# Two orders changed in an eight-core transformer kernel: row-tiled maximum scores, and alternated exponentials and copies

### Which function is being tuned?

```python
# 1. first attention: 16 query heads of 64, 4 key/value heads, rotary, causal
q = rope(x @ Wq); k = rope(x @ Wk); v = x @ Wv            # k, v repeated over 4 heads
att = softmax(where(tril, q @ k.T / sqrt(64), -inf))
y = (att @ v) @ Wo
# 2. nine feed-forward experts (one shared, eight routed, top 2), gelu, 128 -> 512 -> 128
# 3. second attention: 16 heads of 8, no mask
q, k, v = x @ w_Q, x @ w_K, x @ w_V
y = softmax(q @ k.T / sqrt(8)) @ v
# 4. four feed-forward experts, top 2, gelu
```

### What was edited?

`c_max_scores` now gives TensorE only the head's own 32 rows of `qst` and `kst`; the two heads of a step lie on different groups of 32 rows. The values are the same, since the other rows of `kst` are zero. In the first attention, ScalarE's loop does the exponentials of the first head, the copy of the first head, the exponentials of the second head, and the copy of the second head, where it did both heads' exponentials and then both copies.

```diff
@@ c_max_scores (TensorE, second attention)
                 for s in range(2):
-                    last = pe.matmul(ps[:, 2 * (m % 2) + s, :], qst[:, n, i * P:i * P + P],
-                                     kst[:, 4 * n + 2 * pair + s, :], start=True, stop=True)
+                    rows = slice(32 * (2 * pair + s), 32 * (2 * pair + s) + 32)
+                    last = pe.matmul(ps[:, 2 * (m % 2) + s, :], qst[rows, n, i * P:i * P + P],
+                                     kst[rows, 4 * n + 2 * pair + s, :], start=True, stop=True)
                 last.then_inc(c_s1, 1)
@@ ScalarE, first attention
-            def a_softmax(n):
+            def a_softmax(n, tiles=range(2)):
                 act.wait_ge(a_nm, n + 1)
                 if n >= 3:
                     act.wait_ge(a_tr, 2 * (n - 2))
-                for s in range(2):
+                for s in tiles:
...
-            def a_transposed(n):
+            def a_transposed(n, tiles=range(2)):
                 width = 2 * P if n % 3 == 2 else T
                 if n >= 3:
                     act.wait_ge(a_y_ps, n - 2)
-                for s in range(2):
+                for s in tiles:
                     act.wait_ge(a_tr, 2 * n + s + 1)
...
             for n in range(UNITS + 1):
-                if n + 1 < UNITS:
-                    a_softmax(n + 1)
-                if n >= 1:
-                    a_transposed(n - 1)
+                for s in range(2):
+                    if n + 1 < UNITS:
+                        a_softmax(n + 1, (s,))
+                    if n >= 1:
+                        a_transposed(n - 1, (s,))
```

### What does the profiler show before the change?

How to read it: one execution, slowest core, us unless ns; L and a number is a source line. 1 busy time by engine, 2 the same in 40 slices (tenths; PEclk the granted TensorE clock), 3 DMA queues, 4 the chain that set the end, 5 groups by cost and what they waited for, 6 DMA issues and landing times.

```text
span 296.8 us, 4857 instructions; the slowest of 8 cores (295.4 to 296.8 us)
## 1 busy us (share of the span) xinstructions
PE 270.9 (91%) x1717; PEld 179.4 (60%) x1717; DVE 194.6 (66%) x437; ACT 183.0 (62%) x375; POOL 116.1 (39%) x105
## 2 busy tenths in 40 slices
PE   6897898898898886999999999998999999899993
PEld 2563675676676662877777784454555443398682
DVE  3645556656656638389777667798888842828865
ACT  2257756746756650799667851795676678079740
POOL 4689999999900004110003506994000000413001
PEclk9799999999999997999999999999999999999998
DMA  6435786910000190000000000000000000000001
GB/s 152 149 89 106 198 213 163 250 32 2 0 3 3 41 242 2 0 2 0 1 0 2 0 0 0 3 0 0 0 2 0 0 3 1 0 2 0 0 2 35
DMA packets 10316, 12.63 MB, mean 43 GB/s; under 512 B 2698, under 2 KB 5156, under 8 KB 10292
## 3 DMA queue, kind: packets, MB, share of 16 engines
q1 hardware_dynamic: 10164, 12.12, 15.8%
q0 software_dynamic: 32, 0.07, 0.3%
q10 hardware_dynamic: 96, 0.13, 0.2%
HBM read 9.43 MB, written 0.26 MB: 33 GB/s over the span
## 4 chain that ended last, share of the span: by engine, by line
PE 51%; DVE 6%; ACT 4%; issue 1%; POOL 0%; DVEq 0%
PE ps L562 9%; PE ps L563 8%; PE ps L564 8%; PE ps L889 6%; PE ps L900 5%; PE ps L863 4%; PE ps L551 3%; ACT kst L1134 3%; DVE st L1196 2%; PE ps L761 2%; DVE mv L1201 1%; DVE x L1243 1%; PE ps L875 1%; PE ps L915 1%; DVE mv L1205 1%
## 5 line engine op out<-in xcount | busy, mean ns | idle before, releaser
L419 POOL TENSOR_TENSOR rstd<-mv,neghalf 128x2 f32<-128x2 f32 x16 | 11.5, 720 | 117.6 <-DVE mv L1205 116.8
L1038 ACT ACTIVATE pb<-ps,nm 128x384 f32<-128x384 f32 (+2 forms) x64 | 33.3, 532 | 23.3 <-DVE nm L1288 23.3
L1288 DVE TENSOR_REDUCE nm<-ps 128x2 f32<-128x1024 f32 (+3 forms) x32 | 25.6, 822 | 30.4 <-PE ps L629 30.4
L1395 DVE TENSOR_TENSOR hidl<-hid,hidh 128x1024 fp32r<-128x1024 f32 x26 | 31.5, 1224 | 20.4 <-ACT hidh L1103 20.2
L1158 ACT ACTIVATE pt<-ps 128x512 f32<-128x512 f32 x64 | 34.3, 599 | 15.3 <-PE ps L889 15.1
L1506 DVE TENSOR_REDUCE nm<-ps 128x2 f32<-128x1024 f32 x32 | 38.0, 1219 | 7.3 <-PE ps L863 6.7
L551 PE MATMUL ps<-still 128*128 128x512 bf16 x91 | 27.5, 430 | 5.0 <-DVE mv L1205 3.2
L1048 ACT ACTIVATE ptt<-ps 128x512 f32<-128x512 f32 (+1 forms) x48 | 22.7, 533 | 10.1 <-PE ps L651 10.1
L1099 ACT ACTIVATE hid<-ps,f0b 128x512 f32<-128x512 f32 x36 | 23.3, 682 | 8.8 <-PE ps L564 8.7
L1103 ACT ACTIVATE hidh<-hid 128x1024 fp32r<-128x1024 f32 x26 | 27.6, 1063 | 0.8
L1318 DVE SCALAR_TENSOR_TENSOR yacc<-ps,rsum,yacc 128x128 f32<-128x128 f32 x60 | 18.8, 343 | 10.8 <-issue 4.5
(11 more groups left out here) (254 smaller groups left out, 599.5 us busy)
## 6 DMA issues: line engine op xcount, KB each, us to landing
f0w<-f0w SPq DMA_DIRECT2D x12, 256.0 KB, 4.7
f1w<-f1w SPq DMA_DIRECT2D x8, 256.0 KB, 6.8
q<-oab SPq DMA_DIRECT2D x30, 64.0 KB, 2.5
f0w_late<-f0w SPq DMA_DIRECT2D x6, 256.0 KB, 6.4
k<-oab SPq DMA_DIRECT2D x8, 64.0 KB, 2.0
wo<-wo SPq DMA_DIRECT2D x4, 128.0 KB, 3.4
x<-x SPq DMA_DIRECT2D x2, 128.0 KB, 2.4
wq<-wqa SPq DMA_DIRECT2D x1, 256.0 KB, 4.4
```

What stands on the lines that cost most here:

```text
L1038: act.activation(pb[:, n % 3, s, c], ps[:, s_bank(n, s), c], ACT.Exp, bias=nm[:, n % 4, k:k + 1], accum_out=sums[:, n % 8, k:k + 1]).then_ ...
L1288: last = dve.tensor_reduce(nm[:, n % 4, 2 * b:2 * b + 2], ps[:, banks, AT[i]:AT[i] + P * (i + 1)], AX_X, ALU.max, negate=True)
L1395: dve.tensor_tensor(hidl[:, e % 2, two, :], hid[:, e % 2, two, :], hidh[:, e % 2, two, :].bitcast(F32), ALU.subtract).then_inc(f_lo[k], 1)
```

### How long did it take before?

| what | us |
|---|---|
| time, median of 3 runs | 300.38 (299.83 to 301.99) |
| profiled execution's own time | 298.64 |
| its span on the slowest core | 296.8 |
| TensorE (PE) busy | 270.9 (91%) |
| VectorE (DVE) busy | 194.6 (66%) |
| ScalarE (ACT) busy | 183.0 (62%) |
| second attention's maximum scores, L863, 64 matmuls | 19.8 |
| second attention's row maxima, L1506, 32 reductions | 38.0 |
| first attention's copies, L1048, 48 | 22.7 |
| idle of TensorE before the output products, L680 | 7.5, of it 6.6 ended by ACT `ptt` |

### Faster or slower?

Slower: a run takes 0.53% more time than it did.

| | before | after |
|---|---|---|
| time, median of 20 runs | 300.4 us | 301.69 us (300.58 to 303.41) |
| ratio to before, 95% interval | | 1.0053 (1.0032 to 1.0073) |
| span of the profiled execution, slowest core | 296.8 | 299.3 |
| mean granted clock of TensorE, median core of each die | 0.986, 0.990 | 0.951, 0.950 |
| TensorE busy | 270.9 | 274.9 |

The kernel became slower by half a per cent. On core 3 the first attention gives 2.8 us, and the second takes 4.2 us back (1.8 + 2.4 us); the rest is 0.6 us shorter, and the span grows from 296.8 to 297.6 us. Executions or cores that stood at a granted clock near 0.81, as the kernel before and every variant of it can, are left out of the ratios and the spans (318.14 and 332.36 us of the 20 runs before are taken for such); the others are called undisturbed.

A forecast was written before the change was run, and what follows sets the result against it. It took waits between TensorE and ScalarE to bound both attentions. From 300.4 us it took 0.7 us for the second attention and 2.9 us for the first, giving 296.8 us, range 294.9 to 299.4 us.

The forecast's parts named there:

- Opening of the second attention: Second attention, steps before the first exponential scores: they wait for ScalarE's key copies and keep their length.
- the last few maximum scores before the first exponential round: Second attention, where nothing of ScalarE is awaited: five pairs at most keep a gain of 0.1 to 0.2 us each.
- The prediction's terms for the second attention: 0 to 0.05 us for each of some ten rounds plus the last pairs' gain; sum given as 0.5 to 1 us.
- Steady rounds of the second attention: Second attention: time taken from maximum scores returns as a wait for ScalarE's bank; gain 0 to 0.05 us a round.
- First attention: Once in three units, an earlier first copy starts weighted values 0.45 us sooner, eight groups; 2.5 to 3.5 us gained.
- The way to the other side that was named: First attention, where ScalarE's copy waits for transposes: second head's exponentials wait too, 0.5 us per group, about 301 us.

The follow-up runs named there:

- the alternation alone: Kernel after the change with maximum scores on 128 rows again, only ScalarE's new order in the first attention kept: median span 293.2 us, 2.6 us under the kernel before.

### Why was the prediction wrong?

It forecast 296.8 us (294.9 to 299.4), and 301.69 us came.

**The cause.** With the row-tiled maximum scores the opening of the second attention gave TensorE less work, and the clock granted to TensorE fell there from 1.00 to 0.50 for some 10 to 20 us. ScalarE's key copies and VectorE's maxima pace the opening, so TensorE doesn't move on when its matmuls get shorter. Four maximum scores take 0.43 us where they took 0.93, so the opening's 22 need about 2.75 us less, an estimate (11 pairs at a half of 0.50 us). On core 3 everything that TensorE did from about 192.5 to 209.6 us took twice as long: 16.2 against 14.5 us with the alternation alone up to the first exponential scores, and 48.0 against 45.5 us from there to the last, 4.2 us in all. With the 128 rows put back in the eleven opening steps alone, the kernel took 296.31 us against 299.14 before (ratio 0.9896) and the mean clock was 0.98 or more on all 32 core executions. Of the 160 core executions of the changed kernel, 159 had a mean clock under 0.98, with a median span of 298.5 us, and the one that kept 0.983 took 293.2 us. Filling the time again, with the 32 rows kept, also brought the clock back: added warm matmuls (matmuls on an unused tile) on 18 of 20 core executions, each opening pair given twice on 65 of 80.

**What stays open** is what in the shorter work the clock follows. Idle time as the trace counts it is not enough: one core of the changed kernel lost the clock with TensorE busy 3.84 us of 4, a core of the kernel before kept it with 3.70 us of 4, and with the alternation alone a core kept it through a stretch busy 1.49 us of 2. Time at work and rows at work changed together in all of these runs but the one that gave the pairs twice, and that one still changed the array work.

**Opening of the second attention: wrong, and this is the step that failed.** The prediction said that the opening steps wait for ScalarE's key copies "and keep their length", and that the last few maximum scores before the first exponential round could keep 0.5 to 1 us. It treated TensorE time off the path as free to remove, and put the cost of removing it at nothing; it was 1.8 us in the opening and 2.4 us behind it. The waits were read rightly: the key copies took 9.7 us in both kernels, and with the gaps filled by warm matmuls the opening was 14.6 us long, 14.4 before. But the work removed there was what held the clock. The kernel's own warm matmuls in this stretch were a sign that was there to be read. Whether the last few maximum scores could keep a gain at full clock no run shows, since in each run that held the clock the time was filled again. The prediction's terms for the second attention also add up to 0.5 to 1.5 us (up to 0.5 for ten rounds, 0.5 to 1 for the last scores), where it wrote 0.5 to 1; that slip is small beside the 4.2 us.

**Steady rounds of the second attention: right.** The step was that a shorter group of maximum scores is given back as a wait of the second exponential score for ScalarE, read off from one round that already had half of them. Measured: maximum scores 0.93 to 0.43 us, the exponential pair behind them 0.51 to 0.98 us, round 3.08 to 3.07 us. With the clock held, first to last exponential scores took 45.3 us with short maximum scores (warm matmuls in the opening) and 45.5 us with long ones.

**First attention: right in kind and size.** The step was that the first copy comes one head's exponentials earlier, so the output products no longer wait, and the weighted values start 0.45 us earlier in each of eight groups, 2.5 to 3.5 us in all. Measured: 0.48 us in the group shown, with the end of the second copy where it was (1.61 and 1.59 us after the scores' start), 79.0 to 76.2 us for the stage, 1.0 us less than eight times 0.48, and 293.2 against 295.8 us of span with the alternation alone.

**The way to the other side that was named** (the second head's exponentials held up behind a copy that waits for the transposes) did not cost what the prediction feared: the stage got shorter by 2.8 us. The slowdown came from a part that the prediction had not listed as a risk at all, and the chance of 0.04 for slower by over 1% was for the wrong mechanism. The outcome itself, +0.53%, lies within 1%.

### What carries over to other kernels?

Before shortening matmuls that aren't on the path, look at what TensorE does with the time. If it is going to wait for another engine, the granted clock can fall, and the matmuls that are on the path afterwards pay for it; here 4.2 us for a saving that was worth nothing. Look for warm matmuls in the stretch, and keep full-size matmuls where TensorE is paced by others. Whether row tiles pay where the others wait for TensorE, no run here shows. Where two engines take turns over two banks, a round that already has less of the work tells what removing the rest will give.

### What did the runs show of the hardware that I had not expected?

- How little idle time stood ahead of the fall: 0.48 us of 4 at 188 to 192 us on core 3, 0.16 us of 4 at 186 to 190 us on core 7, with no single wait over 0.4 us before a matmul on core 2.
- How badly the busy time sorts the cores: the kernel before kept the clock on core 3 with 3.70 us of 4 busy at 184 to 188 us, and with the pairs given twice a core kept it with 3.46 us of 4 while another lost it with 3.79 us.
- Once at 0.50, the clock stayed there though TensorE was busy almost all the time: the windows of core 2 show 0.50 from 195 to 210 us with 14.74 us of 15 busy. Core 7 of the same execution was back at 1.00 by 200 us and had a span of 294.4 us, where the others had 297.6 to 299.3. When the clock comes back differs from core to core, and what decides it was not found.
- Twice as many 32-row pairs kept the mean clock at 0.98 or more on 65 of 80 core executions. Whether few rows count for something of their own is neither shown nor excluded.
- The seam between the first attention and the experts is another such place: from the last output product to the first expert matmul it took 7.7 us on core 3 and 9.2 us on core 2 of the changed kernel. The clock was 0.50 in this stretch in the kernel before as well, and came back at 114 us on core 3, and after 116 us on core 2.
